# Layer-norm scratch widened to a whole tile, the gate projection moved to other PSUM banks, and the second FFN product released chunk by chunk

**Trace summary.** One profiled execution on the slowest core, in us unless ns is written; L12 is line 12 of the kernel. 1 busy time (PEld: TensorE's weight loads), 2 busy tenths in 40 slices (PEclk: granted clock), 3 DMA queues, 4 the chain that ended last, 5 costly groups with the idle time before them and its releaser, 6 DMA issues.

```text
span 2105.9 us, 14812 instructions; the slowest of 8 cores (2089.4 to 2105.9 us)
## 1 busy us (share of the span) xinstructions
PE 1371.9 (65%) x5667; PEld 615.8 (29%) x5768; DVE 905.2 (43%) x925; ACT 332.4 (16%) x392; POOL 26.9 (1%) x42
## 2 busy tenths in 40 slices
PE   1544354324288839874896589568956885897598
PEld 0111153301133314331342234223422331343243
DVE  1777878645622371246225521643164226213310
ACT  1111122011131013002300220032002200310220
POOL 0000000000000000000000000000000000000000
PEclk9766677656699979986998799879978997999799
DMA  6233446431032513240324024311522160224123
GB/s 125 100 120 120 120 140 180 145 114 40 0 120 60 180 40 120 80 173 26 120 100 180 25 96 148 131 51 70 192 87 80 61 219 0 100 98 162 40 100 140
DMA packets 73237, 221.44 MB, mean 105 GB/s; under 512 B 4512, under 2 KB 37280, under 8 KB 54720
## 3 DMA queue, kind: packets, MB, share of 16 engines
q1 hardware_dynamic: 60208, 167.79, 24.0%
q0 software_dynamic: 12960, 52.69, 7.1%
HBM read 189.28 MB, written 33.55 MB: 106 GB/s over the span
## 4 chain that ended last, share of the span: by engine, by line
PE 56%; DVE 27%; issue 6%; DMA 5%; ACT 5%; DVEq 0%; POOL 0%; ACTq 0%; POOLq 0%; SPq 0%
PE pb L947 20%; PE pb L898 20%; PE pb L766 6%; PE pb L354 3%; PE pb L439 2%; DVE cb L380 2%; DVE xnb L546 2%; DMA woT_b<-woT 2%; DVE cb L381 2%; DMA wsl<-wprojT 2%; PE pb L554 1%; DVE e1t L677 1%; DVE yb L747 1%; DVE cb L468 1%; DVE cb L469 1%
## 5 line engine op out<-in xcount | busy, mean ns | idle before, releaser
L898 PE MATMUL pb<-xnb,wcmb_st 128*128 128x512 bf16 x2003 | 468.9, 395 | 151.6 <-DVE xnb L877 103.1
L947 PE MATMUL pb<-r2b,wproj_st 128*128 128x512 bf16 x2008 | 445.4, 381 | 10.2 <-DVE r2b L927 6.9
L898 PEld LDWEIGHTS pb<-xnb,wcmb_st 128*128 128x128 bf16 x2048 | 206.1, 101 | 414.4 <-issue 193.5
L947 PEld LDWEIGHTS pb<-r2b,wproj_st 128*128 128x128 bf16 x2048 | 200.5, 98 | 254.2 <-issue 16.7
L927 DVE TENSOR_TENSOR r2b<-r2b 128x4096 bf16<-128x4096 bf16 x32 | 73.4, 2292 | 389.1 <-ACT r2b L919 389.1
L964 DVE TENSOR_TENSOR xn<-xn,pb 128x512 f32<-128x512 f32 x64 | 44.0, 688 | 377.7 <-PE pb L947 377.7
L919 ACT ACTIVATE r2b<-pb 128x512 bf16<-128x512 f32 x256 | 152.0, 597 | 290.9 <-PE pb L898 290.8
L766 PE MATMUL pb<-yb,woT_b 128*128 128x512 bf16 x503 | 127.7, 418 | 13.1 <-DVE yb L747 12.5
L839 ACT ACT_TABLE_LOAD x8 | 10.3, 1283 | 732.1 <-DVE statB L833 732.1
L554 PE MATMUL pb<-xb,ones_b 128*128 128x512 bf16 x63 | 27.3, 610 | 127.5 <-DVE xb L547 127.5
L301 PE MATMUL pb<-GTb,v_b 16*128 16x512 bf16 x64 | 22.1, 450 | 115.4 <-DVE wr L308 115.2
(11 more groups left out here) (110 smaller groups left out, 1153.7 us busy)
## 6 DMA issues: line engine op xcount, KB each, us to landing
wcmb_st<-wcmb_sc SPq DMA_DIRECT2D x64, 1024.0 KB, 5.2
wproj_st<-wproj_sc SPq DMA_DIRECT2D x64, 1024.0 KB, 5.9
x_s<-xT POOLq DMA_DIRECT2D x8, 2048.0 KB, 8.6
yT<-xn POOLq DMA_DIRECT2D x8, 2048.0 KB, 8.5
wsl<-wfcT SPq DMA_DIRECT2D x4, 2048.0 KB, 8.7
wslB<-wfcT SPq DMA_DIRECT2D x4, 2048.0 KB, 9.2
wcmb_sc<-wr POOLq DMA_DIRECT2D x8, 1024.0 KB, 4.1
wsl<-wprojT SPq DMA_DIRECT2D x4, 2048.0 KB, 10.0
```

Of the source, the lines that this page charges most:

```text
L898: i2 = te.matmul(pb[b][:], wcmb_st[:, hs % 2, dc, (hc % 4) * 128:(hc % 4 + 1) * 128], xnb[:, p, dc], start=(dc == 0), stop=(dc == DCH - 1))
L947: i2 = te.matmul(pb[b][:], wproj_st[:, oc % 2, kc, :], r2b[:, kc], start=(kc == 0), stop=(kc == hch - 1))
```

**Starting point.**

| quantity | value |
|---|---|
| times of two runs | 2105.78 and 2152.57 us |
| profiled execution | 2107.49 us |
| its span on the slowest core | 2105.9 us (8 cores: 2089.4 to 2105.9) |
| PE (matmul) busy | 1371.9 us, 65% |
| PEld (weight load) busy | 615.8 us, 29% |
| DVE (VectorE) busy | 905.2 us, 43% |
| ACT (ScalarE) busy | 332.4 us, 16% |
| chain that ended last | PE 56%, DVE 27%, issue 6%, DMA 5%, ACT 5% |
| mean granted TensorE clock of that core | 0.829 |

**Reference program.**

```python
x = x + attn(layernorm(x))     # x: 16 x 2048 x 1024, float32
x = x + ffn(layernorm(x))

def attn(x):
    delta = sigmoid(x @ W_t.T + b_t) * 0.99 + 0.01
    Bu = x @ W_b.T + b_b                       # 16 states
    h = scan(h[t] = exp(A * delta[t]) * h[t-1] + Bu[t])
    return (h @ W_c.T + b_c + x * D) @ W_o.T + b_o

def ffn(x):                                    # 1024 -> 4096 -> 1024
    h = bitlinear(x, w_fc) + gate * (x @ v.T @ fast_b.T @ u.T)
    r = maximum(h, 0)
    return bitlinear(r * r, w_proj)
```

**Change tried.** A scratch tile `tls` of 8 chunks takes the place of `tmp2` in both layer norms. It lies over the first 16 KB per partition of `r2b`, the squared activations that `ffnB` reads; the first layer norm therefore waits for `ffnB` of the tile before. Each layer norm becomes one block of multiplications and one block of subtractions with one wait between them. The gate projection goes to banks 2 and 3; `ffnA` now waits for `_nz`, which reads them. The first output of `ffnB` waits for each quarter of `r2b` where it is first read, and not for all four at the start.

```diff
+        tls = alloc("tls", [128, DCH, TT], F32, at=r2b_at)
...
-    def emit_front1b(j, rs):
+    def emit_front1b(j, rs, ffb_guard):
...
+        def _m1(ve, j=j, rs=rs, ffb_guard=ffb_guard):
+            wait(ve, "vector", "s_S", rs)
+            wait(ve, "vector", "s_V", run["tls"])
+            wait(ve, "vector", "s_T", ffb_guard)
+            ve.tensor_tensor(out=qA, in0=mA, in1=rstdA, op=ALU.mult)
+            for dc in range(DCH):
+                last = ve.tensor_tensor(out=tls[:, dc], in0=src[:, dc],
+                                        in1=rstdA, op=ALU.mult)
+            inc(last, "s_V")
...
+        def _s1(ve, j=j, md=md):
+            wait(ve, "vector", "s_V", md)
+            for dc in range(DCH):
+                last = ve.tensor_tensor(out=xnb[:, p, dc], in0=tls[:, dc],
+                                        in1=qA, op=ALU.subtract)
+            inc(last, "s_V")
...
         def _butp(te, j=j):
             wait(te, "tensor", "s_V", ln1c_done[j])
-            wait(te, "tensor", "s_V", run["wo_stt"])
             for dc in range(DCH):
-                te.matmul(pb[4][0:NS, :], wbtT_b[:, dc, 0:NS], xnb[:, p, dc],
+                te.matmul(pb[2][0:NS, :], wbtT_b[:, dc, 0:NS], xnb[:, p, dc],
...
-                i2 = te.matmul(pb[5][0:NS, :], wbtT_b[:, dc, NS:2 * NS], xnb[:, p, dc],
+                i2 = te.matmul(pb[3][0:NS, :], wbtT_b[:, dc, NS:2 * NS], xnb[:, p, dc],
...
-        nz = ctr["s_V"]
+        nz = run["nz"] = ctr["s_V"]
...
         def _ffa(te, i=i, S0=S0):
             wait(te, "tensor", "s_V", ln2_done[i])
+            wait(te, "tensor", "s_V", run["nz"])
...
+        def _m2(ve, j=j, rs=rs):      # and _s2: as _m1 and _s1, with xn32, rstdB, qB
...
         def _ffb(te, i=i, V0=V0):
-            wait(te, "tensor", "s_V", r2_done[i])
             for oc in range(DCH):
...
                 for kc in range(hch):
+                    if oc == 0 and kc % QS == 0:
+                        wait(te, "tensor", "s_V", sq_chunks[i][kc // QS])
...
-            emit_front1b(i + 2, rs1)
+            emit_front1b(i + 2, rs1, ffb_last[i])
```

More of the change, by code:

```diff
@@ L151, in build_nc @@
         wr8 = alloc("wr8", [128, 2, DCH, TT], BF16, at=xb_at)
+        tls = alloc("tls", [128, DCH, TT], F32, at=wsl_at)
     pb = [nc.alloc_psum_tensor(f"pb{i}", [128, TT], F32) for i in range(8)]
@@ L531, in build_nc @@
     ffa_last = {}
-    run = {"statsv1": 0, "wo_stt": 0, "final": 0, "yb": 0, "tmp2": 0}
+    sq_chunks = {}
+    ffb_last = {}
+    run = {"statsv1": 0, "wo_stt": 0, "final": 0, "yb": 0, "tmp2": 0,
+           "tls": 0, "nz": 0}
     def emit_front1(j):
@@ L603, in emit_front1 @@
         return rs
-    def emit_front1b(j, rs):
+    def emit_front1b(j, rs, ffb_guard):
         p = j % 2
         src = x_s[:, p]
[L608 to L634, removed]
+        def _m1(ve, j=j, rs=rs, ffb_guard=ffb_guard):
[3 more added lines that the diff above has]
+            ve.tensor_tensor(out=qA, in0=mA, in1=rstdA, op=ALU.mult)
+            last = None
+            for dc in range(DCH):
+                last = ve.tensor_tensor(out=tls[:, dc], in0=src[:, dc],
+                                        in1=rstdA, op=ALU.mult)
+            inc(last, "s_V")
+        blk.vector(_m1)
+        md = ctr["s_V"]
+        def _s1(ve, j=j, md=md):
+            wait(ve, "vector", "s_V", md)
+            last = None
+            for dc in range(DCH):
+                last = ve.tensor_tensor(out=xnb[:, p, dc], in0=tls[:, dc],
+                                        in1=qA, op=ALU.subtract)
+            inc(last, "s_V")
+        blk.vector(_s1)
+        ln1c_done[j] = run["tls"] = ctr["s_V"]
     def emit_front2(j):
@@ L654, in _nz @@
             wait(ve, "vector", "s_T", bp)
-            ve.tensor_scalar(out=e1t[:], in0=pb[5][0:NS, :], scalar1=-1.0,
+            ve.tensor_scalar(out=e1t[:], in0=pb[3][0:NS, :], scalar1=-1.0,
                              scalar2=nbt[:, 0:1], op0=ALU.mult, op1=ALU.add)
-            inc(ve.tensor_scalar(out=but[:], in0=pb[4][0:NS, :],
+            inc(ve.tensor_scalar(out=but[:], in0=pb[2][0:NS, :],
                                  scalar1=bb_s[:, 0:1], scalar2=None, op0=ALU.add), "s_V")
         blk.vector(_nz)
-        nz = ctr["s_V"]
+        nz = run["nz"] = ctr["s_V"]
         def _e1(sc, nz=nz):
@@ L854, in emit_back2, with _s2 @@
         rs = ctr["s_S"]
[L856 to L882, removed]
+        def _m2(ve, j=j, rs=rs):
+            wait(ve, "vector", "s_S", rs)
+            wait(ve, "vector", "s_V", run["tls"])
+            ve.tensor_tensor(out=qB, in0=mB, in1=rstdB, op=ALU.mult)
+            last = None
+            for dc in range(DCH):
+                last = ve.tensor_tensor(out=tls[:, dc], in0=xn32[:, p, dc],
+                                        in1=rstdB, op=ALU.mult)
+            inc(last, "s_V")
+        blk.vector(_m2)
+        md = ctr["s_V"]
+        def _s2(ve, j=j, md=md):
+            wait(ve, "vector", "s_V", md)
+            last = None
+            for dc in range(DCH):
+                last = ve.tensor_tensor(out=xnb[:, p, dc], in0=tls[:, dc],
+                                        in1=qB, op=ALU.subtract)
+            inc(last, "s_V")
+        blk.vector(_s2)
+        ln2_done[j] = run["tls"] = ctr["s_V"]
     def emit_ffnA(i):
@@ L922, in emit_ffnA @@
         QS = max(1, hch // 4)
+        sqc = {}
         def _sq2(ve, S0=S0):
@@ L930, in _sq2 @@
                                      op=ALU.mult), "s_V")
+                sqc[qq] = ctr["s_V"]
         blk.vector(_sq2)
         r2_done[i] = ctr["s_V"]
+        sq_chunks[i] = dict(sqc)
     def emit_ffnB(i):
@@ L937, in emit_ffnB @@
         V0 = ctr["s_V"]
+        QS = max(1, hch // 4)
         def _ffb(te, i=i, V0=V0):
-            wait(te, "tensor", "s_V", r2_done[i])
             for oc in range(DCH):
@@ L951, in emit_ffnB @@
         blk.tensor(_ffb)
+        ffb_last[i] = ctr["s_T"]
         def _wsC(sy, i=i):
@@ L996, in build_nc @@
     blk.sync(_wsA0)
-    emit_front1b(0, emit_front1(0))
+    emit_front1b(0, emit_front1(0), 0)
     emit_front2(0)
@@ L1001, in build_nc @@
     emit_back2(0, s2)
-    emit_front1b(1, emit_front1(1))
+    emit_front1b(1, emit_front1(1), 0)
     emit_front2(1)
```

**Forecast.** The prediction took VectorE's chain of layer norms and gate to set the time between a tile's output projection and the next first FFN product. Sum: 2107 - 18 (norms) - 7 (quarter waits) = 2082 us, range 2066 to 2108 us.

**After the run.** The edit saved 1.1% of the run time.

The changed kernel took 2085.0 us at the median of its runs; against the kernel before, run on the same chips, the ratio is 0.9893, with a 95% interval of 0.9859 to 0.9927: 22.5 us less on 2106. The medians contain some executions in which the cores of one die ran at a lower clock; the ratio doesn't. The profiled execution took 2083.44 us, with a span of 2081.9 us on its slowest core.

What follows compares the result with a forecast made beforehand.

Steps and rivals of the forecast that it cites:

- The price of a wait: In VectorE's layer norms: each inner wait costs 0.19 us more, and 7 become 1, so 1.1 us less per norm.
- Sixteen norms, all on the path, make 18 us: Layer norms on VectorE: 6 x 0.19 = 1.1 us saved in each of sixteen, all on the path, 18 us.
- The quarter waits should remove 6.9 us: Second FFN product, two last tiles only: the wait on the whole squared tile, 6.9 us, goes; elsewhere statistics hide it.
- The bank wait priced at 0: First FFN product: starts about 1.2 us later, but its 16 matmuls finish over 4 us before ScalarE comes; cost 0.
- The strongest counter-argument of the forecast: First FFN product: bank wait pushes 16 matmuls and 1.2 us behind the gate chain in 7 turns; 49 us back, 2131 us.
- The guard and the place of the scratch tile: First norm's wait for `ffnB`: met already, since VectorE has added that product's outputs before; the scratch tile itself costs nothing.

**Why the prediction was right, and which of its terms were off.**

The forecast was 2082 us, 1.2% less, with a range of 2066 to 2108 and a chance of 0.87 for a change within 2%; the change took 2085.0 us at the median, with a ratio of 0.9893 (0.9859 to 0.9927). **The main cause of the 22.5 us is that waits were taken off the path: the layer norms on VectorE, which TensorE waits for, are 1.17 us shorter each, and that alone gave 13.5 us; TensorE no longer stands in front of the second FFN product in the last two tiles, and that alone gave 11 us.** A kernel with only the norms changed had a ratio of 0.9936 (0.9916 to 0.9955), one with only the quarter waits 0.9946 (0.9926 to 0.9965). The two sum to 25 us, which agrees with the 22.5 us within the intervals; 2 us of the difference lie in one stage, told below. But both sizes in the forecast were off, in opposite directions.

A turn, below, is the time from one tile's ReLU table load to the next; the first of them, turn 0, and the five full turns behind it hold the same instructions.

- **The price of a wait, right.** The forecast read 0.19 us for each wait of VectorE on its own last result, and 6 of them less per norm, 1.1 us. Measured from the first instruction of the norm to what follows: 10.99 us before, 9.82 after. The Trainium skill, VectorE: DVE Perf Modes, section "The DRAIN you can't avoid", reports eight copies that took the same time with a semaphore after each as with one after the last, and says that the semaphore costs nothing extra. The rows here, in which the next instruction waits for that semaphore, differ, and they decide: without a wait the next instruction starts 0.61 us after the last, across one 0.80 us.
- **"Sixteen norms, all on the path, make 18 us", the term that was too large.** They are all on the path, but 13.5 us arrived. The loss lies in the five full turns, each of which has two norms: 2 x 1.17 us went off VectorE's chain, and the turn got 1.0 us shorter (202.4 to 201.4). Outside them about as much as was saved arrived, or more: with only the norms changed, 3.3 us for the three norms up to the first ReLU, 3.1 for the two in turn 0, and 2.6 for the one in the turn of the last tile but one. The forecast has no term for TensorE's clock, which changed with the time that VectorE took.
- **Where it went: TensorE's clock.** In every full turn TensorE works for some microseconds at the 1.2 GHz level behind its stands. In a full turn of the changed kernel it spent 11.0 us at that level in the first FFN product and the statistics behind it, before 8.8 us; in the second product none in either. Work that TensorE paces takes double the time there (3.4 us at that level made the second product 1.7 us longer), so the 2.2 us more cost 1.1 us; another 0.2 us went in the output projection (16.0 to 16.2 us from its first matmul to its last). This sums to the 1.3 us that is missing. In turn 0, with the same work, the low clock went the other way, 9.5 to 8.3 us, and that turn returned 0.8 us more than the norms saved. The Trainium skill, TensorE: Matmul & The Clock Gate, section "What's actually happening", says that the array is throttled by default, that activity releases it, and that the place of the change varies with where the first matmul falls. The rows agree: 0.84 granted over the first 11 us behind a stand of 3.34 us, 1.00 without the stand. They also show that a stand of this length isn't always followed by the fall: with only the norms changed, the same stand of 3.34 us was followed by no low clock in the last tile but one (256 matmuls in 55.4 us) and by 3.4 us of it in the last (57.1 us), on all eight cores.
- **Shown by doses, and by turns of one kernel.** With none, one, two and four VectorE instructions left out of the changed kernel per turn (0, 0.6, 1.2 and 2.4 us), the full turns took 201.4, 200.0, 198.2 and 197.9 us. The first 1.2 us returned 3.2, the next 1.2 us 0.2. With one left out all 40 turns (8 cores, 5 turns) lie in two groups, 198.6 to 199.2 and 200.6 to 201.3, with none between. TensorE's time at the 1.2 GHz level moves with it: 11.0 us without, 7.6 with two instructions less, 9.2 with four less. For two the sum closes: 1.2 us of VectorE and half of 3.4 us make 2.9 of the 3.2. Within one kernel, where VectorE's work is the same in every turn, the long turns are those with more low clock: with one instruction left out 10.9 us against 8.5 in the short ones, and in the kernel before 10.9 us in its 12 long turns against 7.7 in the 28 short. Why just these lengths of a turn are stable was not isolated: I changed VectorE's work and read the clock, and made no run that changes the clock alone; what sets the moment at which it falls stays open.
- **"The quarter waits should remove 6.9 us", too small.** The stand went, 3.4 us in each of the two last tiles. With it went the low clock that followed: the second product's 256 matmuls took 57.1 us before and 55.4 after (medians), 1.7 us each time. That makes 10.2 us; the kernel with the quarter waits alone got 10.3 us shorter in these two stages. With the norms changed too, the low clock of the first of them was already gone, so the two parts together gave 5.7 us there and not 5.1 + 2.6.
- **The bank wait priced at 0, right.** The forecast argued that the 16 first matmuls would still be done before ScalarE, which has the gate's exponentials ahead of the ReLU, comes to them. TensorE stood 4.32 us behind them after (5.92 before), and the ReLU's table load came 10.01 us behind the start of the gate's evacuation before and 10.02 after. With the gate back in banks 4 and 5 and the wait gone the kernel had a ratio of 0.9888 (0.9871 to 0.9906) against 0.9893, and turns of 201.4 us, the same. The strongest counter-argument of the forecast, 49 us for this wait, fell with it.
- **The guard and the place of the scratch tile, right at 0.** VectorE goes from its last instruction for the statistics to the norm's first without a wait on the second product: it starts 2.20 us after a cast of 2.29 us (940.05 and 942.25 us in the timeline of core 5 after).

The norms were overpriced by 4.5 us and the quarter waits underpriced by 4, so the sum came within 3 us of the median. That closeness is luck: the direction, the two causes and the free bank wait were right, the sizes were not. The total alone would have hidden both errors; the stages showed them.

**What to carry to other kernels.**

Before a wait is removed, ask which engine's chain ends last at that place: here ScalarE's gate chain did, so a wait in front of TensorE was free while each wait inside VectorE's norms made the chain 0.19 us longer. Look behind a stand of TensorE for slow matmuls: 3.4 us of standing cost 1.7 us more in both tiles of the kernel before, and none in one tile of another kernel with the same stand, so read it in each trace. And don't expect a saving of one or two microseconds in a repeated turn that has such stands to arrive one to one: compare stage by stage, over several cores and turns, before the saving is called lost or won.

**What the runs showed that I had not expected.**

- A turn's length answered to VectorE's work in steps: 201.4 us, then two lengths about 2 us apart, then 198.2, then 197.9 us, for equal or doubled doses. 1.2 us less of work returned 3.2 us in one place and 0.2 us in the next.
- The kernel before already had two lengths: 28 of its 40 full turns took 201.4 to 202.3 us and 12 took 203.5 to 204.5. The change removed the long ones and hardly shortened the others: its 40 turns took 201.0 to 201.9 us.
- The same stand of TensorE in front of the second product, 3.34 us, was followed by a low clock in one tile and not in the other.
